# Second mixture of experts in whole tiles of one expert pair, with the residual added on TensorE

### What does this kernel compute?

```python
# L1_ffn: H = 128, I = 256, E = 8, TOP_K = 2
logits = jnp.einsum('bsh,he->bse', x, Wr) + br
routing_weights, expert_indices = jax.lax.top_k(logits, TOP_K)
routing_weights = jax.nn.softmax(routing_weights, axis=-1)
c = jnp.sum(jax.nn.one_hot(expert_indices, E, dtype=x.dtype) * routing_weights[..., None], axis=-2)
gate = jnp.einsum('bsh,ehi->besi', x, W1)
up = jnp.einsum('bsh,ehi->besi', x, W3)
h = jax.nn.silu(gate) * up
y = jnp.einsum('besi,eih->besh', h, W2)
out = jnp.einsum('bse,besh->bsh', c, y)
...
x = _layernorm(x + _L1_ffn_ref(x, ...), axis=-1)
```

### Which lines change?

Groups are now whole tiles: every tile holds rows of one pair, and the tiles of a pair are padded to 128 rows. So `GR = (4096 + 28 * 127) // 128 = 59`. One expert pair per tile lets each product take the full array, with weights read in place; the copies of weights are gone. VectorE applies the row weight with the gating product, in two instructions; TensorE adds the residual by a product with the identity into the same bank as the down products; ScalarE copies that bank out. The first step of the sort waits for the constant `rank` alone. The steps of the reciprocal root are spread over several turns of VectorE's loop.

```diff
-HALF = P // 2
-GR = (B * L + PAIRS * (HALF - 1)) // P + 1
+GR = (B * L + PAIRS * (P - 1)) // P
...
-    ROWS, BACK, DEEP = 8, 12, 4
+    ROWS, BACK = 8, 18
...
-        psX, psT, psY, psR = bank("psX", [P, 512]), bank("psT", [P, 2 * NF, P]), bank("psY", [P, 2, D]), bank("psR", [P, 512])
+        psX, psT = bank("psX", [P, 512]), bank("psT", [P, 2 * NF, P])
+        psY = [bank(f"psY{i}", [P, 512])[:, 0:D] for i in range(2)]
...
-                for g in range(GR):
...
-                    for j in range(2):
-                        sp.dma_start(down_w[g % DEEP][:, j], wb[:, bass.ds(who[1][j] * NF, NF)]).then_inc(down_in[g % DEEP][j], 16)
...
-                def up(g, who):
+                def up(g):
+                    who = experts(pe, g)
                     pe.wait_ge(x_sb, g + 1)
                     if g >= 2:
-                        pe.wait_ge(h_done, g - 1)
+                        pe.wait_ge(h_done, 2 * g - 2)
                     for j in range(2):
-                        pe.wait_ge(up_in[j], g + 1)
-                        nc.tensor.matmul(psH[g % 2][0:HALF, j], xT[g % 2][:, 0:HALF], wac[:, bass.ds(who[0][j], 1)].rearrange("p a f -> p (a f)"),
-                                         start=True, stop=True)
-                        mm = nc.tensor.matmul(psH[g % 2][HALF:P, j], xT[g % 2][:, HALF:P], up_w[g % 2][j][:, :], start=True, stop=True)
+                        mm = nc.tensor.matmul(psH[g % 2][:, j], xT[g % 4][:, :], wac[:, bass.ds(who[j], 1)].rearrange("p a f -> p (a f)"),
+                                              start=True, stop=True)
...
                 def down(g, who):
+                    if g >= 2:
+                        pe.wait_ge(z_done, g - 1)
+                    nc.tensor.matmul(psY[g % 2], xT[g % 4][:, :], ident[:, :], start=True, stop=False)
                     pe.wait_ge(t_sb, g + 1)
-                    if g:
-                        pe.wait_ge(z_done, g)
                     for j in range(2):
-                        pe.wait_ge(down_in[g % DEEP][j], 16 * (g // DEEP) + 16)
                         for k in range(NF):
-                            nc.tensor.matmul(psY[0:HALF, j], hT[g % 2][:, j, k * P:k * P + HALF],
-                                             wb[:, bass.ds(who[0][j] * NF + k, 1)].rearrange("p a d -> p (a d)"),
-                                             start=(k == 0), stop=(k == NF - 1))
-                            mm = nc.tensor.matmul(psY[HALF:P, j], hT[g % 2][:, j, k * P + HALF:(k + 1) * P], down_w[g % DEEP][:, j, k],
-                                                  start=(k == 0), stop=(k == NF - 1))
+                            mm = nc.tensor.matmul(psY[g % 2], hT[g % 2][:, j, k * P:(k + 1) * P], wb[:, bass.ds(who[j] * NF + k, 1)].rearrange("p a d -> p (a d)"),
+                                                  start=False, stop=(j == 1 and k == NF - 1))
...
-                    act.activation(up_w[g % 2][1][:, :], wac[:, bass.ds(who[1][1], 1)].rearrange("p a f -> p (a f)"), ACT.Copy).then_inc(up_in[1], 1)
...
+                def keep(g):
+                    act.wait_ge(y_ps, g + 1)
+                    act.activation(z[:, g], psY[g % 2], ACT.Copy).then_inc(z_done, 1)
...
-                dve.wait_ge(const, 7)
+                dve.wait_ge(ranked, 1)
                 link(v.tensor_tensor(lg[:, :, :], lg[:, :, :], every(br[:, :], BLOCKS), ALU.add))
...
-                    v.tensor_tensor(h[g % 2][:, :, :], pre[g % 2][:, :, :], psH[g % 2][:, :, F:2 * F], ALU.mult).then_inc(h_done, 1)
-
-                def add(g):
-                    rw = row[g % ROWS]
-                    dve.wait_ge(y_ps, g + 1)
-                    v.scalar_tensor_tensor(z[:, g], psY[:, 0], rw[:, D:D + 1], rw[:, 0:D], ALU.mult, ALU.add).then_inc(z_step, 1)
-                    dve.wait_ge(z_step, g + 1)
-                    v.scalar_tensor_tensor(z[:, g], psY[:, 1], rw[:, D + 1:D + 2], z[:, g], ALU.mult, ALU.add).then_inc(z_done, 1)
...
+                    v.scalar_tensor_tensor(h[g % 2][:, j], pre[g % 2][:, j], row[g % ROWS][:, D + j:D + j + 1], psH[g % 2][:, j, F:2 * F], ALU.mult, ALU.mult)\
+                        .then_inc(h_done, 1)
...
-                    v.tensor_copy(up_w[g % 2][0][:, :], wac[:, bass.ds(who[1][0], 1)].rearrange("p a f -> p (a f)")).then_inc(up_in[0], 1)
```

More of the change, by code:

```diff
@@ L1853, in stage_pairs @@
     NF = F // P
-    WORDS = -(-2 * GR // 4)
+    WORDS = -(-GR // 4)
     NB = 4
-    ROWS, BACK, DEEP = 8, 12, 4
+    ROWS, BACK = 8, 18
     batches = [range(i, min(i + NB, GR)) for i in range(0, GR, NB)]
@@ L1881, in stage_pairs @@
         picked = tmp("picked", [P, BLOCKS, PAIRS])
-        halves, ends, first, one = (tmp(n, [P, PAIRS]) for n in ("halves", "ends", "first", "one"))
+        tiles, ends, first, one = (tmp(n, [P, PAIRS]) for n in ("tiles", "ends", "first", "one"))
         slot, col, pos = (tmp(n, [P, BLOCKS]) for n in ("slot", "col", "pos"))
@@ L1892, in stage_pairs @@
         row = [tmp(f"row{i}", [P, XW]) for i in range(ROWS)]
-        xT = [tmp(f"xT{i}", [D, P]) for i in range(2)]
+        xT = [tmp(f"xT{i}", [D, P]) for i in range(4)]
         pre, h, hT = ([tmp(f"{n}{i}", [P, 2, F]) for i in range(2)] for n in ("pre", "h", "hT"))
-        up_w = [[tmp(f"up_w{i}{j}", [D, 2 * F]) for j in range(2)] for i in range(2)]
-        down_w = [tmp(f"down_w{i}", [P, 2, NF, D]) for i in range(DEEP)]
         z = sb["spare"][:, 0:GR * D].rearrange("p (g d) -> p g d", d=D)
@@ L1900, in stage_pairs @@
         psH = [bank(f"psH{i}", [P, 2, 512]) for i in range(2)]
-        psX, psT, psY, psR = bank("psX", [P, 512]), bank("psT", [P, 2 * NF, P]), bank("psY", [P, 2, D]), bank("psR", [P, 512])
+        psX, psT = bank("psX", [P, 512]), bank("psT", [P, 2 * NF, P])
+        psY = [bank(f"psY{i}", [P, 512])[:, 0:D] for i in range(2)]
         const, b_in, step, exped, recip, w_step, weighed, selected, counted, upto_done, placed = (sem(n) for n in (
             "const", "b_in", "step", "exped", "recip", "w_step", "weighed", "selected", "counted", "upto_done", "placed"))
-        hot, found, decoded, paired, packed, read, stored, bias_in = (sem(n) for n in (
-            "hot", "found", "decoded", "paired", "packed", "read", "stored", "bias_in"))
+        hot, found, decoded, paired, packed, read, stored, bias_in, ranked, turned = (sem(n) for n in (
+            "hot", "found", "decoded", "paired", "packed", "read", "stored", "bias_in", "ranked", "turned"))
         row_in = [sem(f"row_in{i}") for i in range(ROWS)]
[L1908 to L1911, removed]
+        x_ps, x_sb, h_ps, silu, h_done, t_ps, t_sb, y_ps, z_done, statted, root, shifted, n_done, sent = (sem(n) for n in (
+            "x_ps", "x_sb", "h_ps", "silu", "h_done", "t_ps", "t_sb", "y_ps", "z_done", "statted", "root", "shifted", "n_done", "sent"))
         x_dram, out = io["xe_dram"], io["out"].rearrange("b l d -> (b l) d")
@@ L1918, in experts @@
         def experts(eng, g):
-            at = eng.value_load(words[0:1, g // 2:g // 2 + 1], min_val=0, max_val=2 ** 24 - 1) if g % 2 == 0 else experts.word[eng]
+            at = eng.value_load(words[0:1, g // 4:g // 4 + 1], min_val=0, max_val=2 ** 24 - 1) if g % 4 == 0 else experts.word[eng]
             experts.word[eng] = at
-            return [[(at >> (12 * (g % 2) + 6 * s + 3 * j)) & (E - 1) for j in range(2)] for s in range(2)]
+            return [(at >> (6 * (g % 4) + 3 * j)) & (E - 1) for j in range(2)]
         experts.word = {}
         halves_of = [psH[0][:, i, 0:BLOCKS // 2 * PAIRS].rearrange("p (n e) -> p n e", e=PAIRS) for i in range(2)]
-        ps_count, ps_total, ps_words = psX[0:BLOCKS, 0:PAIRS], psT[:, 0, 0:PAIRS], psR[0:1, 256:256 + WORDS]
-        ps_found = psR[:, 0:GR]
+        ps_count, ps_total, ps_words = psX[0:BLOCKS, 0:PAIRS], psT[:, 0, 0:PAIRS], psX[0:1, 256:256 + WORDS]
+        ps_found = psX[:, 384:384 + GR]
         with nc.Block(no_gpsimd_drain=True) as block:
@@ L1935, in _ @@
                 sp.wait_ge(stored, 16)
-                sp.wait_ge(read, 1)
-                sp.wait_ge(v_in, 16 * 3)
-                for g in range(GR):
-                    if g >= DEEP:
-                        sp.wait_ge(y_ps, g - DEEP + 1)
-                    who = experts(sp, g)
-                    for j in range(2):
-                        sp.dma_start(down_w[g % DEEP][:, j], wb[:, bass.ds(who[1][j] * NF, NF)]).then_inc(down_in[g % DEEP][j], 16)
-                for i in range(DEEP):
-                    for j in range(2):
-                        sp.wait_ge(down_in[i][j], 16 * ((GR - 1 - i) // DEEP + 1))
             @block.gpsimd
             def _(pool):
-                pool.iota(rank[:, :], pattern=[[-1, E]], base=E, channel_multiplier=0, allow_small_or_imprecise_dtypes=True)
+                pool.iota(rank[:, :], pattern=[[-1, E]], base=E, channel_multiplier=0, allow_small_or_imprecise_dtypes=True).then_inc(ranked, 1)
```

(133 more changed lines are left out.)

### What does the profiler show before the change?

One profiled execution on the slowest core, in us unless ns is written; L12 is line 12 of the kernel. 1 busy time (PEld: TensorE's weight loads), 2 busy tenths in 40 slices (PEclk: granted clock), 3 DMA queues, 4 the chain that ended last, 5 costly groups with the idle time before them and its releaser, 6 DMA issues. The chain is left out here.

```text
span 852.6 us, 38533 instructions
## 1 busy us (share of the span) xinstructions
PE 630.1 (74%) x15734; PEld 473.7 (56%) x15734; DVE 433.6 (51%) x1547; ACT 341.3 (40%) x874; POOL 322.9 (38%) x655
## 2 busy tenths in 40 slices
PE   5777104787888485646999399999814799999994
PEld 4556103677777485625999266676612354554452
DVE  3664260122222235872555345646658467676774
ACT  4554100121212121413788335455410455656563
POOL 3578301111111284034443343455340435554634
PEclk9798555578877768857999689999955799999997
DMA  3000213111111390064665211111005333333430
GB/s 108 4 19 15 70 54 96 43 59 65 60 64 59 90 284 0 1 123 137 188 208 162 56 37 37 31 35 34 7 1 101 90 97 102 101 113 101 105 92 24
DMA packets 66568, 65.49 MB, mean 77 GB/s; under 512 B 12639, under 2 KB 56078, under 8 KB 66224
## 3 DMA queue, kind: packets, MB, share of 16 engines
q1 hardware_dynamic: 61200, 54.38, 21.2%
q0 software_dynamic: 5280, 10.00, 5.5%
HBM read 20.70 MB, written 11.93 MB: 38 GB/s over the span
## 5 line engine op out<-in xcount | busy, mean ns | idle before, releaser
L2044 PE MATMUL e_psH<-wac,e_xT 128*64 x184 | 91.2, 619 | 0.5 <-ACT e_xT L2104 0.5
L2046 PE MATMUL e_psH<-e_up_w,e_xT 128*64 128x512 f32 x184 | 91.2, 619 | 0.0
L1991 POOL DMA_INDIRECT e_row<-xe_dram,e_read_at x46 | 44.7, 972 | 72.3 <-DVE spare L2231 44.0
L533 POOL TENSOR_TENSOR tb<-tinv,mb 128x128 f32<-128x128 f32 x64 | 24.4, 403 | 113.2 <-PE d_psY L543 113.2
L1996 POOL DMA_INDIRECT out<-spare,e_write_at x46 | 46.3, 1006 | 47.4 <-ACT spare L2121 37.1
L1177 POOL DMA_INDIRECT e_row<-xe_dram,e_read_at x39 | 37.2, 953 | 50.5 <-DVE spare L1340 33.2
L543 PE MATMUL d_psY<-vk_now,tb 32*32 32x48 f32 x1024 | 17.6, 229 | 51.4 <-DMA vk_now<-vk 44.5
L2224 DVE TENSOR_TENSOR e_h<-e_pre,e_psH 128x512 f32<-128x512 f32 x46 | 31.6, 687 | 42.3 <-ACT e_pre L2110 42.3
L2065 PE MATMUL e_psY<-vb,e_hT 128*64 x368 | 50.5, 281 | 2.9 <-issue 2.9
L1263 ACT ACTIVATE e_hT<-mid_ps,e_b 128x128 f32<-128x128 f32 x156 | 45.0, 384 | 14.2 <-PE mid_ps L1219 14.2
L2068 PE MATMUL e_psY<-e_down_w,e_hT 128*64 128x128 f32 x368 | 50.5, 281 | 0.0
(11 more groups left out here) (386 smaller groups left out, 1863.6 us busy)
## 6 DMA issues: line engine op xcount, KB each, us to landing
e_down_w<-vb SPq DMA_DIRECT2D x92, 128.0 KB, 2.0
e_up_w<-wa SPq DMA_DIRECT2D x39, 256.0 KB
xe_dram<-xe SPq DMA_DIRECT2D x2, 2080.0 KB, 13.9
vk_now<-vk SPq DMA_DIRECT2D x16, 192.0 KB
kq_now<-kq SPq DMA_DIRECT2D x16, 192.0 KB
outs_dram<-spare SPq DMA_DIRECT2D x9, 256.0 KB, 2.8
r<-in_L_attn_hidden_states SPq DMA_DIRECT2D x8, 256.0 KB, 3.8
gk_now<-gk SPq DMA_DIRECT2D x16, 128.0 KB, 2.0
```

The costliest lines, as they stand in the source:

```text
L1991: pool.indirect_dma_start(out=row[g % ROWS][:, :], out_offset=None, in_=x_dram, in_offset=bass.IndirectOffsetOnAxis(ap=read_at[:, g:g + 1] ...
L2044: nc.tensor.matmul(psH[g % 2][0:HALF, j], xT[g % 2][:, 0:HALF], wac[:, bass.ds(who[0][j], 1)].rearrange("p a f -> p (a f)"), start=True, s ...
L2046: mm = nc.tensor.matmul(psH[g % 2][HALF:P, j], xT[g % 2][:, HALF:P], up_w[g % 2][j][:, :], start=True, stop=True)
```

### How fast was the old version?

| | |
|---|---|
| time, median of 3 runs | 859.43 us (856.09 to 860.75) |
| profiled execution | 854.49 us, span 852.6 us |
| TensorE busy over the whole span | 630.1 us (74%) |
| set-up of the last stage (sort, from 632 to 661 us) | VectorE busy 25.89 of 29 us |
| loop over the tiles (from 668 to 838 us) | TensorE busy 170.00 of 170 us, VectorE 115.58, ScalarE 99.99, GpSimd 80.00; mean granted clock 0.99 |
| end (from 838 to 853 us) | TensorE busy 2.85 of 15 us, VectorE 7.06, GpSimd 5.90 |

### What happened to the run time?

The edit cost 3.3% of the run time.

The changed kernel takes 886.73 us (median of 10 runs, 883.75 to 914.5) against 859.74 us (median of 10) of the kernel before. The ratio is 1.0329, 95% interval 1.0283 to 1.0374: slower by 27 us, where 58 us were forecast.

What follows compares the result with a forecast made beforehand. The prediction took TensorE to bound the last stage's loop: 859.4 us, plus 62 for 59 tiles at about 3.96 us instead of 46 at 3.74, minus 4 saved at the start, made 917 us, range 908 to 925.

Steps and rivals of the forecast that it cites:

- the copies of weights, the adds and the transfers: Last stage's loop: VectorE and ScalarE busy about two thirds of the time, so removing these ends no wait there.
- A pair of half products: TensorE in the last stage: a pair and a full-array product cost the same, 0.137 and 0.138 us a record.
- the product with the identity: TensorE's loop in the last stage: two added records per tile, 0.21 to 0.27 us.
- The direction, slower: Whole kernel: slower by over 0.5%, given a chance of 0.96.
- the term: TensorE's loop: 59 tiles at about 3.96 us instead of 46 at 3.74, 234 us, 62 us more than 172.
- The smaller terms: Last stage outside the steady loop: savings before it, 4 us in the sum, and an end about as long.
- The set-up: Start of the last stage: the sort's first step no longer waits for all constants, 2 to 3 us saved.
- the first tiles: Start of the last stage's loop: no more wait for copies of weights, about 1 us saved.
- The end: End of the last stage: 15 us of roots, norms and scatters, staying about as long.

### Why was the prediction wrong in its size?

**Main cause.** The kernel became slower because 59 tiles are computed instead of 46, on an engine, TensorE, that waits for no other engine in the steady loop. It became slower by only 27 us because each tile takes less of TensorE: 3.38 us instead of 3.74, with one product more in it. 59 x 3.38 - 46 x 3.74 = 27.4 us. What went away from each tile is the time of four changes between products on half the array's columns and products on all of them, about 0.14 us each.

**What was right.** The loop is bound by TensorE before and after, so the copies of weights, the adds and the transfers that were dropped ended no wait in its steady turns. A pair of half products costs what a full one does (starts of up products 0.43 us apart, of down products 0.11 us, in both kernels), and the product with the identity costs 0.22 us (0.21 to 0.27 were forecast). The direction, slower, was right.

**The step that failed.** The prediction said that a tile keeps its 3.74 us and gains the identity product, about 3.96 us, so that 59 tiles add 62 us. The prices of the products were equal, but 3.74 us was not only products. At each change of the column split TensorE started the next weight load together with its own product, while in the changed kernel the load starts 0.11 to 0.43 us before, under the running product. Four changes in a turn made 0.58 us of the 3.74: 3.74 - 0.58 + 0.22 = 3.38. Over 59 tiles the term was too large by 59 x 0.58 = 34 us, which is the whole miss of 30 us and 4 us more. The lost time was hidden in the view that was used: TensorE's busy share was 170 of 170 us, since the modelled end of a product lies behind the start of the next one even where no load ran ahead. The steps from start to start of the products show it: 0.59 us for four turned blocks where the changed kernel takes 0.44.

That it is the change of split, and nothing else that went with the second set of weights, was shown on the chip. The changed kernel with its products cut into halves again, without any copy of weights (the second half of the rows took the weights of two fixed experts), took 3.95 us a turn, which is the 3.96 us that had been forecast for full products, and its last stage 33.7 us more. With the same halves, and the down products put right behind the up products, so that a turn has two changes instead of four, it took 3.66 us, and 903.51 us in all. With full products in that same order it stayed at 3.38 us and 886.83 us. So the turn follows the number of changes, 0, 2 and 4: 3.38, 3.66 and 3.95 us. Nor is it the change between turning and multiplying, which the changed kernel makes as often. In the kernel before, the better order alone brought the turn from 3.74 to 3.44 us; the kernel gained 5 us of the expected 13, as every fourth turn got a new wait for the add behind VectorE's roots, 8.5 us in all.

The Trainium skill bears on it: the page "TensorEngine Tiling (Array Packing)", section "Tiling Modes", says that changing the tiling mode, not just the tile, drains the TensorE. This case's traces agree, and give the price, about 0.14 us for a change with fp32 products of this size. Read beside the records' marks 128\*64 and 128\*128, it would have given the prediction a reason for the term, though not its size.

**The smaller terms.** The set-up and the first tiles were to save 4 us, and the set-up saved 1.0: the sort starts 1.8 us earlier, not 2 to 3, since the transfer of the bias is the next thing waited for, and the first up product still waits for the second gathered row. In the kernel before it waited for that row too and not for copies of weights, so that the 1 us forecast for the first tiles had no wait to end. The end was to stay as long and grew by 6.8 us, from 8.9 to 15.7: the norms run seven turns behind, so that eleven scatters of 1.29 us each are left when TensorE is done, where there were six. From the first up product to the last down product the stage grew by 24.1 us rather than 27.4. Of these 3.3 us, 2.9 are waits of TensorE in the last two tiles of the kernel before, 0.41 and 2.47 us:

```profile
838.58 0.32 PE L2065 MATMUL e_psY<-vb,e_hT 128*64 x1 [0.41 <-issue]
...
842.14 0.32 PE L2065 MATMUL e_psY<-vb,e_hT 128*64 x1 [2.47 <-issue]
```

There the one bank of the down products was emptied by VectorE's adds, the second time behind the roots of a batch, and the add ended at 841.93 us. The changed kernel has two such banks, emptied by ScalarE, and shows no such wait. So the adds did end a wait, behind the steady loop. The three parts, -1.0, +24.1 and +6.8, make 29.9 us in the two traces, 27 us in the medians; against the 58 us that were forecast, the tile was 34 us too dear and the smaller terms together 6 us too cheap.

### What carries over to other kernels?

Count the changes between column splits in a loop that TensorE bounds, and put products of one split next to one another: each change cost about 0.14 us here, more than turning a block of 128 rows (0.11 us). Read a bound engine's turn from start to start of its instructions, not from its busy share, and ask of each step what it would take alone. When a stage gets more lag between its steps, look at what is left to do behind the last tile.

### What did the runs show of the hardware?

- A weight load of TensorE starts under the running product when both use the array in the same column split (0.11 to 0.43 us ahead of its product in the changed kernel), and together with its own product when the split changes (690.50 and 690.50 us in the kernel before); each change takes about 0.14 us at a granted clock of 1.00 (2.4 GHz).
- Two products on the two halves of the columns run side by side for the price of one on all columns (starts of down products 0.11 us apart, of up products 0.43 us, in both); two changes of split in a turn rather than four give half of the loss back.
